# Splitting a group's output weights at the head of its first slot, freed head by head

## The diff under test

TensorE counts a new semaphore, s_wofree, up after each head but the last of the group's last output product. ScalarE waits for that count, head by head, and only for the last head on s_acc. Its copy of the first head moves ahead of exponent 0, and the third head's copy from behind ctxhi to ahead of exponent 2. VectorE takes the first head's low part ahead of ptlo instead of behind the reciprocal, and the third head's ahead of ctxlo instead of behind exponent 3's maximum. The heads are taken in the order 0, 1, 2, 3 instead of 0, 3, 1, 2.

```diff
--- before.py
+++ after.py
@@ -42,7 +42,7 @@
 SPLIT_AT = {(0, 0): [0, 1], (0, 3): [2], (1, 0): [3, 4, 5]}
 
 FILLS = [(2, 0, 2), (2, 0, 2), (2, 1, 2, 3), (3, 0, 1, 1, 3)]
-WO_ORDER = [0, 3, 1, 2]
+WO_ORDER = [0, 1, 2, 3]
 WO_POOL = 1
 CTX_HALVES = [slice(0, 2 * P), slice(2 * P, 4 * P)]
 
@@ -110,7 +110,7 @@
         s_dve = sem("s_dve")
         s_xn, s_xnT, s_ht, s_hhi, s_hlo = sem("s_xn"), sem("s_xnT"), sem("s_ht"), sem("s_hhi"), sem("s_hlo")
         s_whi, s_wlo, s_wohi, s_wolo = sem("s_whi"), sem("s_wlo"), sem("s_wohi"), sem("s_wolo")
-        s_wolo_pool = sem("s_wolo_pool")
+        s_wolo_pool, s_wofree = sem("s_wolo_pool"), sem("s_wofree")
         s_proj, s_rope, s_rot, s_qkhi, s_qklo = sem("s_proj"), sem("s_rope"), sem("s_rot"), sem("s_qkhi"), sem("s_qklo")
         s_vt, s_vtr, s_vhi, s_vlo = sem("s_vt"), sem("s_vtr"), sem("s_vhi"), sem("s_vlo")
         s_scores, s_negmax, s_exp, s_rinv, s_prob = sem("s_scores"), sem("s_negmax"), sem("s_exp"), sem("s_rinv"), sem("s_prob")
@@ -436,6 +436,8 @@
                             turn_rows(between)
                         last = three(bank[:, :], ctxhi[:, h * P:(h + 1) * P], ctxlo[:, h * P:(h + 1) * P],
                                      wo["hi"][:, h, :], wo["lo"][:, h, :], n == 0, n == R - 1)
+                        if (b, i) == (B - 1, NT - 1) and n < R - 1:
+                            last.then_inc(s_wofree, 1)
                     last.then_inc(s_o, 1)
 
                 def bank_free(g, b, i, items, what):
@@ -648,6 +650,7 @@
                     if last and bc_before(*following(g, b, i)[1:]) > bc_before(b, i) and more:
                         broadcast(b, i)
 
+                pe.sem_inc(s_wofree, R - 1)
                 with pe.Fori(0, G - 1) as g:
                     for b in range(B):
                         for i in range(NT):
@@ -807,18 +810,22 @@
 
                     def wo_high(h):
                         if (b, i) == (0, 0):
-                            if h == WO_ORDER[0]:
+                            if h == 0:
                                 act.wait_ge(s_rawo, 16 * g + 16)
+                            if h < R - 1:
+                                act.wait_ge(s_wofree, g * (R - 1) + (h + 1))
+                            else:
                                 act.wait_ge(s_acc, g * SLOTS + 1)
                             nc.scalar.activation(wo["hi"][:, h, :], rawo[:, h, :], ACT.Copy).then_inc(s_wohi, 1)
 
                     if left:
                         qk_high(*left)
+                    wo_high(WO_ORDER[0])
                     exp(0)
                     pt_high(g, b, i, 0)
                     exp(1)
-                    wo_high(WO_ORDER[0])
                     wo_high(WO_ORDER[1])
+                    wo_high(WO_ORDER[2])
                     if i >= 1:
                         pt_high(g, b, i, 1)
                     if second and i >= 1:
@@ -826,7 +833,6 @@
                     exp(2)
                     if (b, i) == (0, 0):
                         ctx_high()
-                        wo_high(WO_ORDER[2])
                     if i == 3:
                         pt_high(g, b, i, 2)
                     exp(3)
@@ -1257,11 +1263,12 @@
 
                     top(0)
                     top(1)
+                    wo_low(0)
                     pt_low(g, b, i, 0)
                     top(2)
                     if more:
                         invert(*nxt, 0)
-                    wo_low(0)
+                    wo_low(2)
                     if (b, i) == (0, 0):
                         ctx_low()
                     if i >= 1:
@@ -1282,7 +1289,6 @@
                             gate_product(i - 1)
                     if len(items) > 1:
                         rope(*items[0])
-                    wo_low(2)
                     if last and (b, i) == (0, 3):
                         row_stats(0)
                     if (b, i) != (0, 0):
```

## The program it belongs to

```python
h = _layernorm(x) * (1 + ca) + sa
q, k, v = h @ Wq + bq, h @ Wk + bk, h @ Wv + bv      # 32, 8 and 8 heads of 128
q, k = _rope(q, pos), _rope(k, pos)
scores = einsum('bgrsd,bgtd->bgrst', qg, k) / sqrt(128)   # causal mask
probs = softmax(scores)
ctx = einsum('bgrst,bgtd->bgrsd', probs, v)
x = x + ga * (ctx @ Wo + bo)
h = _layernorm(x) * (1 + cb) + sb
x = x + gb * ffn(h)                                   # base layer + top-2 LoRA experts
```

## Baseline

| | before |
|---|---|
| median of 3 runs | 911.76 us (911.64 to 912.34) |
| profiled execution: its own time | 910.55 us |
| profiled execution: span of the trace | 908.4 us |
| TensorE (PE) matmul busy | 875.2 us (96%) |
| VectorE (DVE) busy | 632.2 us (70%) |
| GpSimd (POOL) busy | 516.7 us (57%) |
| ScalarE (ACT) busy | 407.7 us (45%) |
| mean granted TensorE clock | 0.981 |

### Its profile

The page is one execution under the profiler, slowest core; times in us unless marked ns, Lnnn a source line. Parts: engine busy times, 40 slices in busy tenths (PEclk is TensorE's granted clock), DMA queues, the critical chain, the costliest instruction groups (busy, mean ns, idle before and its releaser), DMA issues.

```text
span 908.4 us, 14781 instructions
## 1 busy us (share of the span) xinstructions
PE 875.2 (96%) x4448; PEld 724.1 (80%) x4448; DVE 632.2 (70%) x1485; ACT 407.7 (45%) x1008; POOL 516.7 (57%) x520
## 2 busy tenths in 40 slices
PE   6999999999999999999999999999999999979987
PEld 6887888878787888788878888787878887868776
DVE  3566766777677767776767677776767677787786
ACT  2124444453535444545454444535354445544431
POOL 2245566566656565665665655656565655574563
PEclk9788999999999999999999999999999999988999
DMA  8517002010201010100100020101010101020001
GB/s 301 177 55 163 40 1 71 1 46 0 69 0 46 0 69 0 46 0 13 56 8 39 0 69 0 46 0 69 0 46 0 47 0 46 1 70 24 13 15 56
DMA packets 15351, 38.68 MB, mean 43 GB/s; under 512 B 2528, under 2 KB 3168, under 8 KB 13280
## 3 DMA queue, kind: packets, MB, share of 16 engines
q1 hardware_dynamic: 15328, 38.39, 12.8%
HBM read 36.29 MB, written 2.10 MB: 42 GB/s over the span
## 4 chain that ended last, share of the span: by engine, by line
PE 70%; DVE 12%; ACT 7%; issue 5%; POOL 4%; DMA 1%; SPq 0%; ACTq 0%; DVEq 0%; POOLq 0%
PE bank L364 20%; PE bank L366 19%; PE bank L365 19%; PE bank L409 7%; POOL ropeA L902 3%; ACT prob L702 2%; PE bank L469 2%; ACT pthi L708 2%; DVE ropeB L1060 1%; DVE ropeB L1058 1%; DMA acc<-in_x 1%; DVE bank L1074 1%; POOL qklo L907 1%; DVE wolo L1255 1%; DVE ropeA L1056 1%
## 5 line engine op out<-in xcount | busy, mean ns | idle before, releaser
L914 POOL TENSOR_TENSOR prob<-prob,rinv 128x128 f32<-128x128 f32 (+3 forms) x256 | 188.6, 757 | 166.4 <-DVE rinv L1080 166.0
L364 PE MATMUL bank<-hThi,wqkvhi 128*128 128x512 f32 (+1 forms) x448 | 180.6, 403 | 1.4 <-DVE ropeB L1060 1.1
L366 PE MATMUL bank<-hThi,wqkvlo 128*128 128x512 f32 (+1 forms) x448 | 175.3, 391 | 0.0
L365 PE MATMUL bank<-hTlo,wqkvhi 128*128 128x512 f32 (+1 forms) x448 | 175.2, 391 | 0.0
L702 ACT ACTIVATE prob<-bank,negmax 128x128 f32<-128x128 f32 (+3 forms) x256 | 134.4, 525 | 90.6 <-DVE negmax L1074 90.1
L902 POOL TENSOR_TENSOR ropeA<-ropeA,ropeB 128x512 f32<-128x512 f32 x80 | 103.1, 1289 | 104.0 <-DVE ropeB L1060 103.4
L1085 DVE TENSOR_TENSOR ptlo<-bank,pthi 128x512 fp32r<-128x512 f32 x160 | 109.5, 686 | 65.9 <-ACT pthi L708 65.8
L688 ACT ACTIVATE qkhi<-ropeA 128x512 fp32r<-128x512 f32 x80 | 50.5, 632 | 229.7 <-POOL ropeA L902 229.7
L1074 DVE CUSTOM_DVE_ANT_0 bank<-bank,const 128x128 f32<-128x128 f32 (+3 forms) x256 | 125.3, 496 | 21.9 <-PE bank L366 20.2
L907 POOL TENSOR_TENSOR qklo<-ropeA,qkhi 128x512 fp32r<-128x512 f32 x80 | 103.3, 1292 | 60.2 <-ACT qkhi L688 60.2
L364 PE MATMUL bank<-wohi,ctxhi 128*128 128x512 f32 x256 | 106.9, 418 | 3.4 <-DVE ctxlo L1248 1.2
(11 more groups left out here) (150 smaller groups left out, 1491.0 us busy)
## 6 DMA issues: line engine op xcount, KB each, us to landing
rawq<-in_Wq SPq DMA_DIRECT2D x8, 1024.0 KB, 7.4
rawo<-in_Wo SPq DMA_DIRECT2D x8, 1024.0 KB, 4.8
rawo<-in_wmod SPq DMA_DIRECT2D x3, 1024.0 KB, 6.0
acc<-in_x SPq DMA_DIRECT2D x2, 1024.0 KB, 9.2
rawk<-in_Wk SPq DMA_DIRECT2D x8, 256.0 KB, 2.7
rawv<-in_Wv SPq DMA_DIRECT2D x8, 256.0 KB, 3.0
acc<-in_bo SPq DMA_DIRECT2D x8, 256.0 KB, 8.6
out<-acc SPq DMA_DIRECT2D x8, 256.0 KB, 2.0
```

Source lines behind the costliest of these rows:

```text
L364: nc.tensor.matmul(out, whi, xhi, start=start, stop=False)
L365: nc.tensor.matmul(out, whi, xlo, start=False, stop=False)
L366: return nc.tensor.matmul(out, wlo, xhi, start=False, stop=stop)
L914: nc.gpsimd.tensor_tensor(p, p, rinv[:, i % 2, h:h + 1].to_broadcast([P, (i + 1) * P]), ALU.mult).then_inc(s_prob, 1)
```

## Forecast, written ahead of the run

TensorE was taken to bound the first slots in general, with stops hanging on ScalarE's chain; a 0.57 us later head against a shorter tail gave +0.15 us per group, times eight about +1 us: 912.6 us, between 908.5 and 915.5.

## On the chip

The edit hardly moved the run time (+0.33%).

The changed kernel takes 914.61 us (median of 11 runs, 911.49 to 915.88); the kernel before, run beside it, 911.71 us (median of 11, 909.67 to 914.29). The ratio is 1.0033 with a 95% interval of 1.002 to 1.0045: slower by 0.33%, about 3 us.

A forecast was written before the change was run, and what follows sets the result against it.

The forecast's parts named there:

- within 0.2%: Whole kernel: the case that the time stays within 0.2% of the kernel before, chance 0.43.
- slower: Whole kernel: the case that the changed kernel is slower than the one before, chance 0.32.
- A copy of the first head's weights ahead of exponent 0 costs about 0.57 us, and nothing absorbs it.: Head of each group's first slot: the added ScalarE copy delays ptlo, ctxhi, ctxlo, exponent 3 and GpSimd's low part by 0.57 us.
- beside the idle time it has ahead of ptlo: Head of each group's first slot: VectorE's low part moves from the tail beside idle time; no cost was charged.
- The end of the slot gains about what the head loses.: End of each group's first slot: one VectorE low part fewer; per group -0.05 to +0.35 us net, in the middle +0.15.
- Times eight groups.: First slot of all eight groups: the net +0.15 us per group times eight gives about +1 us.
- If the shift did not reach ctxhi, about 1 us in each group would go, to 904 us.: Output product: strongest way to the other side; without the 0.57 us shift at ctxhi, low-part waits go, near 904 us.

## Review

### Why it came out slower, and why the forecast was near

The forecast was 912.6 us in a range of 908.5 to 915.5, with "within 0.2%" the likeliest and "slower" next; the kernel took 914.61 us, slower by 0.33%. The main cause is work put at the head of the first slot of a group, on the chain that TensorE's values product already waited for: that product comes 0.86 us later, counted from ScalarE's copy for qkhi (the high part of a rotated query or key, the slot's first work on ScalarE), in seven of eight groups, and the rest of the slot gives back only 0.46 us, 0.41 us of it at the end. The head's chain is exponent 0, then pthi (ScalarE) and ptlo (VectorE), the two parts of the transposed probabilities that the values product needs.

- *A copy of the first head's weights ahead of exponent 0 costs about 0.57 us, and nothing absorbs it.* Right. It cost 0.52 us: exponent 0 starts 1.06 us behind the qkhi copy instead of 0.54 us. With that copy alone moved ahead of the qkhi copy, into idle time, the values started as early as before (2.35 us behind qkhi), and the kernel took 0.9974 times the time of the one before (0.9955 to 0.9993).
- *VectorE's low part moves up "beside the idle time it has ahead of ptlo".* Here the sum failed: this term was taken as free, and it cost 0.34 us per group. The idle time was 0.81 us and the low part 0.69 us when nothing runs beside it, but at that place GpSimd's subtraction for qklo, the low part of the query or key, was under way, and VectorE's low part took 1.37 us. With qklo alone moved to the end of GpSimd's slot, the low part took 0.69 us, the values started 0.34 us earlier, and the time was that of the kernel before (ratio 0.9999, 0.9979 to 1.0018). With the copy in idle time the low part started 0.07 us ahead of qklo and took 0.69 us too, so that both costs of the head were gone there. In the changed kernel the shift of the head was 0.86 us, not 0.57 us.
- *The end of the slot gains about what the head loses.* The size was right: 0.57 us less the forecast's net loss of 0.15 us in a group makes a gain of 0.42 us, and it measured 0.41 us. With the third head's copy and low part put back to their old places, that gain went (4.09 us from the output product to the addition, as before, and ratio 1.0055): it comes from VectorE making one low part (0.89 us) instead of two (1.71 us) behind exponent 3.
- *Times eight groups.* Seven. The first group has no copy in its way, as ScalarE made it while it waited for the first maximum, and it gained 0.42 us. The sum is 7 x 0.41 - 0.42 = 2.5 us, against +1 us forecast and 2.9 us between the medians. That the forecast came so near is luck in part: the low part taken as free was worth 7 x 0.34 = 2.4 us, and against it stood a copy charged with 8 x 0.57 = 4.6 us that cost 7 x 0.52 = 3.6 us.
- *If the shift did not reach ctxhi, about 1 us in each group would go, to 904 us.* With the first head's copy alone moved into idle time the condition held (ctxhi, the high part of the values product's result, came 3.41 us behind qkhi, as before), and the gain was 0.35 us in a group (a period of 96.08 us against 96.43 us). The waits of the output product do not end with an earlier first and third head: in that kernel too the weight load of the second head waited 0.61 us, for GpSimd's low part, and that of the fourth 0.33 us. Such a wait is not all lost, as weight loads overlap matmuls: beside the 0.61 us the profile shows the matmuls idle for 0.18 us.

The diff speaks of freeing the weights head by head, and as placed this hardly does anything: in the fourth group of the changed kernel the first copy starts at 373.12 us, when VectorE's addition for the slot before, which the old wait stood for, is over (371.61 + 0.69 = 372.30 us). Only with the copy ahead of the qkhi copy is it used: there it starts at 366.87 us, 2 us ahead of that addition, which comes at 368.91 us in that kernel. Whether the finer counting or the new order of the heads costs anything was not tried alone; the two kernels that kept both and had the first copy in idle time were faster than the one before (0.9964 and 0.9974). The parts above add up to 0.40 us of the slot, and the period grew by 0.41 us, which leaves next to nothing for either.

### What to carry to other kernels

Before a piece of work is moved up in an engine's queue, look at what stands behind it there: a wait that TensorE already has on that chain (here 0.31 us for ptlo, before the change) tells that nothing will absorb the shift, while 3 us of idle time one instruction earlier would have. Take the length of a moved instruction from rows in which the other engines do what they will do at the new place, as the same low part took 0.69 us alone and 1.37 us beside qklo. And check the finer release that a change adds against the trace: if the consumer starts later than the old release, it buys nothing.

### What the runs showed of the hardware

VectorE and GpSimd held each other up where both took two operands from SBUF, and the one that started second paid. VectorE's low part of the first head's weights took 1.37 us when it started 0.48 us behind GpSimd's subtraction for qklo. Started 0.07 us ahead of it, with ScalarE's copy moved into idle time, it took 0.69 us, and qklo 1.77 us instead of 1.29 us. The Trainium skill's page "SBUF — State Buffer", in "Who interferes with whom", says that a VectorE instruction with two SBUF inputs contends with a GpSimd instruction that reads SBUF, and that issue order decides who blocks. These rows agree: the second one ended 0.56 us behind qklo in the first case and 1.15 us behind the low part in the other, a little less than it takes alone (0.69 and 1.29 us). The same page of the Trainium skill says that a VectorE instruction with at most one SBUF input does not contend with GpSimd outside the 2-port perf modes. The traces agree: ptlo, which reads one operand from PSUM, took 0.69 us beside qklo in the kernel before, and also with the copy in idle time, where it ran wholly within qklo's 1.77 us.

Two instructions in a row on both engines shared the loss. GpSimd's two normalisations of the probabilities took 1.19 us with no low part beside them (with the third head put back), 1.55 to 1.69 us beside one low part, which itself took 0.67 to 0.89 us, and 2.00 to 2.04 us beside two, which together took 1.69 to 1.71 us.
